# Scores behind the query products, and query sums ahead of maxima and exponentials, in a fused attention and feed-forward kernel

### What does this kernel compute?

```python
x = x + attention(layernorm(x), ctx, Wq, bq, Wkv, bkv, Wo, bo)
#   q = layernorm(x) @ Wq + bq            (1024 x 4096; 32 heads)
#   k, v = split(ctx @ Wkv + bkv)         (8 key and 8 value heads)
#   attn = softmax(q k^T / sqrt(128));  o = attn v;  o @ Wo + bo
x = x + ffn(layernorm(x), W_base, b_base, lora_A, lora_B, router_W, router_b, domain_prior, active)
#   a base product plus four low-rank ones, weighted by a softmax gate
```

### What was edited?

TensorE: in all slots below LAST - 1 the scores of unit u + 3 stand behind the query products of the slot, not ahead of them. ScalarE: the query sums from qx_ps stand ahead of the exponentials. VectorE: the query sums from qy_ps stand ahead of the maxima. The last two hold in all slots.

```diff
--- before.py
+++ after.py
@@ -974,6 +974,9 @@
                 if w == 0 or u == -1:
                     for o_group, h in parts[:2]:
                         high_o(o_group, h)
+                for g_, i in slot_products(u):
+                    if ORDER[g_][i][1] in SUM_X:
+                        store_qx(g_, i)
                 if unit(u + 3):
                     exps(u + 3)
                 if u == LAST:
@@ -987,9 +990,6 @@
                 elif w:
                     for o_group, h in parts:
                         high_o(o_group, h)
-                for g_, i in slot_products(u):
-                    if ORDER[g_][i][1] in SUM_X:
-                        store_qx(g_, i)
                 for n in LATE_JOBS.get(u, ()):
                     store_k(JOBS[n][1])
                 if u in VALUE_SLOTS:
@@ -1254,11 +1254,11 @@
                 row, done = ffn_batches(u)
                 if unit(u + 1) and pt_early(u + 1):
                     pt_low(u + 1)
-                if unit(u + 3):
-                    maxes(u + 3)
                 for g, i in slot_products(u):
                     if ORDER[g][i][1] not in SUM_X:
                         store_qy(g, i)
+                if unit(u + 3):
+                    maxes(u + 3)
                 if u == LAST + 1:
                     second_norm(0)
                 if done is not None:
@@ -1521,8 +1521,9 @@
 
             for u in ALL_SLOTS:
                 row, done = ffn_batches(u)
-                for v in scored_in(u):
-                    scores(v)
+                if u >= LAST - 1:
+                    for v in scored_in(u):
+                        scores(v)
                 if u == LAST - 1:
                     lora_weights()
                 if done is not None:
@@ -1533,6 +1534,9 @@
                     turn_x2(row)
                 for g, i in slot_products(u):
                     product(g, i)
+                if u < LAST - 1:
+                    for v in scored_in(u):
+                        scores(v)
                 for n in LATE_JOBS.get(u, ()):
                     job(n)
                 if unit(u) and projects_first(u):
```

### Where does the old version spend its time?

One profiled execution on the slowest core, in us unless ns is written; L12 is line 12 of the kernel. 1 busy time (PEld: TensorE's weight loads), 2 busy tenths in 40 slices (PEclk: granted clock), 3 DMA queues, 4 the chain that ended last, 5 costly groups with the idle time before them and its releaser, 6 DMA issues.

```text
span 569.9 us, 8998 instructions
## 1 busy us (share of the span) xinstructions
PE 561.5 (99%) x2802; PEld 472.5 (83%) x2802; DVE 370.4 (65%) x658; ACT 329.7 (58%) x982; POOL 294.0 (52%) x301
## 2 busy tenths in 40 slices
PE   8999999999999999999999999999999999989997
PEld 7888888888888888888888888888888888778886
DVE  3773130467786777667766777687667676888755
ACT  5345466575647665666656575646664765664522
POOL 2457597663775473627334652556263525473422
PEclk9999999999999999999999999999999999999999
DMA  8987847356544653564355444544554446332401
GB/s 279 349 212 200 271 131 258 87 151 201 153 113 112 180 160 86 148 167 141 83 149 173 135 117 137 171 113 112 154 148 124 118 111 173 105 91 66 123 37 56
DMA packets 78068, 84.01 MB, mean 147 GB/s; under 512 B 8447, under 2 KB 51455, under 8 KB 77765
## 3 DMA queue, kind: packets, MB, share of 16 engines
q1 hardware_dynamic: 77892, 83.16, 50.5%
q0 software_dynamic: 128, 0.27, 0.1%
HBM read 54.04 MB, written 29.36 MB: 146 GB/s over the span
## 4 chain that ended last, share of the span: by engine, by line
PE 92%; DVE 3%; ACT 2%; DMA 1%; issue 1%; SPq 0%; ACTq 0%
PE out_ps L1410 28%; PE score_ps L1382 9%; PE qx_ps L1318 5%; PE qx_ps L1320 5%; PE qx_ps L1319 5%; PE att_ps L1318 4%; PE att_ps L1319 4%; PE att_ps L1320 4%; PE qy_ps L1318 4%; PE qy_ps L1320 4%; PE qy_ps L1319 4%; PE score_ps L1318 2%; PE score_ps L1319 2%; PE score_ps L1320 2%; PE qy_ps L1480 2%; PE out_ps L1319 1%
## 5 line engine op out<-in xcount | busy, mean ns | idle before, releaser
L872 ACT ACTIVATE prob<-score_ps,neg_max 128x128 f32<-128x128 f32 x256 | 90.7, 367 | 128.3 <-DVE neg_max L1126 128.3
L591 POOL TENSOR_TENSOR wq_lo<-sum_q,wq_hi 128x256 fp32r<-128x256 f32 x64 | 53.2, 838 | 116.1 <-ACT wq_hi L775 116.1
L1410 PE MATMUL out_ps<-wo_hi,ot_hi 128*128 128x512 f32 x224 | 87.3, 390 | 0.6 <-DVE ot_lo L1152 0.6
L1410 PE MATMUL out_ps<-wo_hi,ot_lo 128*128 128x512 f32 x224 | 87.7, 392 | 0.0
L1410 PE MATMUL out_ps<-wo_lo,ot_hi 128*128 128x512 f32 x224 | 87.6, 391 | 0.0
L591 POOL TENSOR_TENSOR wq_lo<-raw_q,wq_hi 128x256 fp32r<-128x256 f32 x48 | 43.4, 913 | 34.8 <-ACT wq_hi L775 34.8
L885 ACT ACTIVATE ot_hi<-att_ps,bias_v 128x512 fp32r<-128x512 f32 x64 | 45.0, 703 | 19.8 <-PE att_ps L1320 19.8
L1152 DVE SCALAR_TENSOR_TENSOR ot_lo<-att_ps,bias_v,ot_hi 128x512 fp32r<-128x512 f32 x64 | 46.9, 733 | 12.1 <-ACT ot_hi L885 10.9
L1318 PE MATMUL qx_ps<-xn_hi,wq_hi 128*128 128x512 f32 x128 | 53.2, 415 | 0.0
L1062 DVE TENSOR_TENSOR pt_lo<-pt_raw,pt_hi 128x512 fp32r<-128x512 f32 x58 | 49.0, 844 | 5.2 <-ACT pt_hi L775 4.7
L872 ACT ACTIVATION_READ_ACCUMULATOR prob<-score_ps,neg_max 128x1 f32 x256 | 52.2, 204 | 0.0
(11 more groups left out here) (234 smaller groups left out, 1340.6 us busy)
## 6 DMA issues: line engine op xcount, KB each, us to landing
pt_kept<-turned SPq DMA_DIRECT2D x256, 64.0 KB, 1.8
pt_raw<-pt_kept SPq DMA_DIRECT2D x64, 256.0 KB, 2.6
raw_q<-in_wq SPq DMA_DIRECT2D x32, 256.0 KB, 3.6
raw_o<-in_wo SPq DMA_DIRECT2D x32, 256.0 KB, 3.4
v_kept<-vst SPq DMA_DIRECT2D x16, 256.0 KB, 4.2
k_kept<-kst SPq DMA_DIRECT2D x12, 256.0 KB, 3.5
ctx_raw<-in_ctx_t SPq DMA_DIRECT2D x8, 256.0 KB, 5.8
raw_v<-in_wv SPq DMA_DIRECT2D x8, 256.0 KB, 5.4
```

The source lines that it names most:

```text
L591: return nc.gpsimd.tensor_tensor(dst, a, b, ALU.subtract)
L872: last = nc.scalar.activation(prob[:, h, :], score_ps[:, par, h * P:(h + 1) * P], ACT.Exp, bias=neg_max[:, par, h:h + 1], accum_out=exp_su ...
L1410: ins = nc.tensor.matmul(project_bank(u)[:, :], s[:, par, cols], m, start=(h == 0 and i == 0), stop=(h == H - 1 and i == 2))
```

### What were the times without the change?

| | |
|---|---|
| time, median of 3 | 571.08 us |
| the profiled execution | 571.72 us, span 569.9 us |
| TensorE matmuls busy | 561.5 us (99%) |
| VectorE busy | 370.4 us (65%) |
| ScalarE busy | 329.7 us (58%) |
| GpSimd busy | 294.0 us (52%) |
| granted TensorE clock | 1.00 |
| slot with one product, 329.06 to 334.76 | 5.70 us: PE 5.70, DVE 3.87, ACT 4.02 busy |
| slot with two products, 302.08 to 309.18 | 7.10 us: PE 7.10, DVE 4.42, ACT 4.77 busy |

### What happened to the run time?

The edit cost 2.6% of the run time.

The changed kernel takes 585.68 us, the median of 4 runs (585.02 to 586.32), against 570.92 us for the kernel before in the same comparison: ratio 1.0255, 95% interval 1.0243 to 1.0268. It is 14.8 us slower, where 3.3 us had been forecast. The profiled execution took 585.9 us with a span of 584.1 us, 14.2 us more than before, at the same granted clock of 1.00. It has the same 8998 instructions; VectorE's busy time is 370.2 us (370.4 before).

What follows compares the result with a forecast made beforehand. The prediction took TensorE to bound the kernel where the change acts; 1.8 us in the last group plus 1.5 us over six earlier groups gave 3.3 us, so 571.1 would become 574.4 us, range 571.8 to 577.5.

Steps and rivals of the forecast that it cites:

- TensorE had little to win: TensorE, outside the start and last group: almost nothing holds it, only 1.9 us of waits for ot_lo; no work removed.
- the sum adds 0.60 us to VectorE's loop: Slots with one product: the query sum, before done while waiting for the exponentials, now precedes the maxima, adding 0.60 us each.
- three slots of the last group would lose 1.8 us: Last group, where VectorE's loop already sets the pace: three slots with maxima after a sum, 0.6 us each, 1.8 us.
- a slack of 0.6 us would shrink to one stall of some 0.25 us: Six earlier groups: ot_lo comes 0.3 to 0.9 us later against 0.6 slack; 0.25 us stall once each, 1.5 us.
- slots with two products have room: Slots with two products, 7.1 us long: VectorE has room there, unlike in slots with one product, 5.7 us.
- the start could be left out of the sum: Start of the kernel: the forecast sum held no term for it, only the last group's 1.8 and six groups' 1.5 us.
- a delay of 0.9 us in a slot with one product: Six groups before the last: the slot's scores end about 0.9 us later, so maxima begin 1.0 to 1.6 us later.

### Why was the prediction right in its direction and wrong in its size?

The main cause of the 14.8 us: in slots whose query products end in qy sums, VectorE now takes those sums ahead of the row maxima, so that they no longer lie in its wait for the exponentials. Its loop from maxima to maxima grew to 6.25 us in slots that TensorE does in 5.72 us, and TensorE waits. With VectorE's order put back alone the kernel took 576.8 us instead of 585.7; with that order alone, in 22 slots of the kernel before, 584.3; with the orders as changed and 0.52 us cut from the loop in those slots, 577.6. The 5.9 us that remain with VectorE's order put back come from the scores' later place, less what ScalarE's new order gives back.

- That TensorE had little to win, as its waits were small and no work was removed: right. None of TensorE's gaps over 0.12 us went away.
- That the sum adds 0.60 us to VectorE's loop in slots with one product: right. VectorE's wait for the exponentials there went from 0.98 to 1.57 us.
- That three slots of the last group would lose 1.8 us: near in size, but not by that sum alone. Slots 54 to 57 lost 2.6 us more than before, and with VectorE's order put back still 1.7 us more.
- That in each of the six groups ahead of it a slack of 0.6 us would shrink to one stall of some 0.25 us, 1.5 us in all: this step failed. Measured were 8.8 us, and 1.8 us with VectorE's order put back. The estimate treated the delay as a single shift of one value, ot_lo in the last slot of a group, with idle time ahead of it to swallow it. But the longer loop feeds itself: its maxima stand behind its own work of the slot before. Two sums in the last slot with two products used up VectorE's room there, and the two loops behind it took 6.72 and 6.25 us against slots of 5.72 (the first with a multiply that took 1.16 us in place of 0.69). TensorE then paid four times in a passage: 0.56 us for the output bank and 0.45 for ot_lo, both from VectorE; 0.13 at an attention product; and 0.23 inside a projection, where it waited for GpSimd's wo_lo, made from a wo_hi that stands behind ScalarE's late exponentials.
- That slots with two products have room: right but for the last one of each group. In the group around 320 us VectorE still waited 1.2 to 1.4 us for the scores in each of the three slots ahead of that one; in it, two query sums took 1.27 us, and no wait was left. With the scores' place changed alone, TensorE also stalled 0.6 us behind the last slot with two qx sums in each of six groups, and the kernel took 583.6 us.
- That the start could be left out of the sum: wrong by 1.2 us. In slot 0 the attention waits for ot_lo, and as long (1.23 us) with the scores' place changed alone.
- The scores' later place was counted as a delay of 0.9 us in a slot with one product, where the product that now goes ahead takes TensorE 1.4 us (330.29 to 331.68 in the trace after), and ScalarE's part not at all. Their costs do not add: scores late alone cost 12.6 us, ScalarE's sums ahead of the exponentials then give back 6 to 7, and VectorE's sums ahead of the maxima take 8.9. With both kinds of sums ahead, putting the scores back made it 2.0 us slower (587.7 us). This fits one slack that all of them use up, but that is inferred from the totals.

The Trainium skill, page "Perfetto Trace Analysis", section "Optimizing Scalar/DVE Operations", says that where ScalarE or VectorE are not saturated, but cause bubbles on other engines, breaking up instructions may let work be done sooner. This case has such an engine: VectorE was busy for 63% of the span, and TensorE's matmuls waited 9.4 us for its ot_lo and y, where it had been 1.9. No run here broke an instruction up; what helped was the order put back and a shorter multiply.

What stays open: some 1.5 us of the added span that no single gap shows, the longer multiply, most stalls of the kernel with the scores' place changed alone, and how ScalarE's order would do alone, which was not run.

### What carries over to other kernels?

An engine that hands work to another and waits for it (maxima, exponentials, reciprocal) should send that work off first and do its independent pieces inside the wait; put ahead, each piece here added its whole length (0.6 us) to the loop. ScalarE shows the other side: its query sums, put ahead, filled a wait of 2.7 us for the maxima and helped. Compare the loop's length, start to start of the same instruction, with the slot of the engine that bounds the kernel: once it is longer, the excess comes back in every such slot, and an estimate by the slack at one place is too small. When several orders are changed at once, price them in combination: here one part repaired what another broke.

### What did the runs show that had not been expected?

The parts were far from additive: 12.6 us for the scores' place alone and 13.5 us for VectorE's order alone in 22 slots, but 14.8 us for all three parts. And an engine at 58% busy, ScalarE, had an order that was worth 6 to 7 us once the scores were late, though no wait for ScalarE is among TensorE's waits before. GpSimd, at 49% busy and with nothing of its list moved, held TensorE six times, as its wo_lo came at the end of the same delayed chain.
